# Rotary projections and cosine products ahead of the conditioning scores and masks in the first two steps of a pair's body

**Trace summary.** The page is one execution under the profiler, slowest core; times in us unless marked ns, Lnnn a source line. Parts: engine busy times, 40 slices in busy tenths (PEclk is TensorE's granted clock), DMA queues, the critical chain, the costliest instruction groups (busy, mean ns, idle before and its releaser), DMA issues.

```text
span 754.6 us, 11454 instructions
## 1 busy us (share of the span) xinstructions
PE 667.8 (89%) x3288; PEld 475.4 (63%) x3289; DVE 486.3 (64%) x1720; ACT 311.6 (41%) x1001; POOL 265.8 (35%) x264
## 2 busy tenths in 40 slices
PE   5797798989999899888869999999888779999987
PEld 4466677666876677666625666566455457677765
DVE  4536785378865888465655677877456865657554
ACT  2535564377635764455301111111134346363541
POOL 0316563252305331522257777400354402221310
PEclk9599899999999999999989999999999899999999
DMA  8899100000000000202555422111132100000000
GB/s 294 268 386 352 65 2 15 1 2 1 1 0 29 1 1 1 95 0 63 158 146 163 116 54 60 45 42 36 56 91 67 40 1 1 15 0 15 1 15 14
DMA packets 45154, 51.16 MB, mean 68 GB/s; under 512 B 8325, under 2 KB 37769, under 8 KB 44848
## 3 DMA queue, kind: packets, MB, share of 16 engines
q1 hardware_dynamic: 39504, 43.09, 17.1%
q0 software_dynamic: 4896, 6.47, 3.3%
q10 hardware_dynamic: 704, 0.99, 0.4%
HBM read 34.91 MB, written 16.52 MB: 68 GB/s over the span
## 4 chain that ended last, share of the span: by engine, by line
PE 58%; DVE 18%; ACT 8%; issue 8%; POOL 5%; DMA 3%; DVEq 0%; SPq 0%; ACTq 0%; POOLq 0%
PE bank L1171 10%; PE bank L433 7%; PE bank L1206 5%; PE bank L456 4%; PE bank L1797 4%; PE bank L467 4%; PE bank L381 3%; PE bank L354 2%; PE bank L326 2%; POOL experts_w_w L1367 2%; ACT experts_w_w L2083 2%; PE bank L1829 2%; PE bank L422 2%; DVE experts_w_w L1999 2%; DVE ffn_qT L664 2%
## 5 line engine op out<-in xcount | busy, mean ns | idle before, releaser
L1171 PE MATMUL bank<-experts_w_w,xT 128*128 x184 | 89.3, 609 | 2.0 <-DVE xT L1213 2.0
L913 POOL TENSOR_TENSOR swapped<-swapped,const 128x512 f32<-128x512 f32 x40 | 51.0, 1280 | 78.4 <-ACT swapped L853 78.2
L433 PE MATMUL bank<-normedT,ffn_wq_wo 128*128 128x256 f32 x256 | 65.6, 404 | 0.0
L918 POOL TENSOR_TENSOR kv_new<-kv_new,kv_old 128x512 f32<-128x512 f32 x32 | 33.3, 1040 | 87.6 <-DVE kv_old L753 87.6
L814 ACT ACTIVATE probs<-probs,neg_max 128x128 f32<-128x128 f32 x128 | 49.8, 390 | 34.1 <-DVE neg_max L592 33.9
L467 PE MATMUL bank<-ffn_wq_wo,ffn_oT 128*128 128x256 f32 x256 | 61.0, 381 | 0.7 <-ACT ffn_oT L895 0.7
L433 PEld LDWEIGHTS bank<-normedT,ffn_wq_wo 128*128 128x128 f32 x256 | 50.5, 202 | 13.6 <-issue 7.0
L814 ACT ACTIVATE kv_new<-kv_new,kv_old 128x128 f32<-128x128 f32 x128 | 49.8, 390 | 17.0 <-DVE kv_old L615 16.3
L1171 PEld LDWEIGHTS bank<-experts_w_w,xT 128*128 128x128 f32 x184 | 33.9, 196 | 28.1 <-issue 27.0
L467 PEld LDWEIGHTS bank<-ffn_wq_wo,ffn_oT 128*128 128x128 f32 x256 | 46.3, 190 | 7.4 <-ACT ffn_oT L895 1.7
L456 PE MATMUL bank<-probsT,ffn_v 128*128 128x512 f32 x64 | 33.9, 611 | 14.5 <-DVE probsT L619 14.5
(11 more groups left out here) (278 smaller groups left out, 1528.4 us busy)
## 6 DMA issues: line engine op xcount, KB each, us to landing
routed_rows<-kv_old SPq DMA_DIRECT2D x17, 512.0 KB, 7.9
experts_w_w<-in_w SPq DMA_DIRECT2D x16, 512.0 KB, 10.7
ffn_wq_wo<-in_w SPq DMA_DIRECT2D x8, 512.0 KB, 5.9
x_in<-routed_rows SPq DMA_DIRECT2D x23, 128.0 KB, 2.1
expert_rows<-cond_v_masked SPq DMA_DIRECT2D x23, 128.0 KB, 1.7
ffn_wq_wo<-in_wq SPq DMA_DIRECT2D x1, 2048.0 KB, 11.7
ffn_wq_wo<-in_wo SPq DMA_DIRECT2D x1, 2048.0 KB, 16.9
x_in<-in_x SPq DMA_DIRECT2D x4, 256.0 KB, 3.2
```

What stands on the lines that cost most here:

```text
L433: last = nc.tensor.matmul(b[:, i * 256:(i + 1) * 256], w, xnT[:, k, :], start=(k == 0), stop=(k == KC - 1))
L913: g.tensor_tensor(sw, sw, sin_b.unsqueeze(1).broadcast_to([P, 4, P]), ALU.mult).then_inc(sin_ready, 1)
L918: g.tensor_tensor(pr, pr, cinv[:, n % 3, :].unsqueeze(2).broadcast_to([P, 4, P]), ALU.mult)\
L1171: last = te.matmul(b[:, :], rowsT[:, k % 2, q, :], w13[:, w, bass.ds(e, 1), q, :], start=(q == 0), stop=(q == KC - 1))
```

**Old kernel.**

| | before |
|---|---|
| median of 3 runs | 751.3 us (744.0 to 756.89) |
| profiled execution | 756.41 us, span 754.6 us |
| mean granted TensorE clock | 0.952 |
| TensorE busy | 667.8 us (89%) |
| VectorE busy | 486.3 us (64%) |
| ScalarE busy | 311.6 us (41%) |
| GpSimd busy | 265.8 us (35%) |

**Reference program.**

```python
def _L0_cond_ref(hidden_states, attention_precision, Wq, Wk, Wv, Wo):
    ...
    scores = jnp.einsum('bhqd,bhkd->bhqk', q, k) / np.sqrt(HEAD_DIM)
    causal = jnp.tril(jnp.ones((s, s), dtype=bool))
    scores = jnp.where(causal, scores, jnp.finfo(scores.dtype).min)
    attn = jax.nn.softmax(scores, axis=-1)
    ...
        def apply_rope(x, cos, sin):
            x1, x2 = jnp.split(x, 2, axis=-1)
            return jnp.concatenate([x1 * cos - x2 * sin, x2 * cos + x1 * sin], axis=-1)
        def attention(x, wq, wk, wv, wo):
            b, s, _ = x.shape
            q = (x @ wq).reshape(b, s, H, HD)
            k = (x @ wk).reshape(b, s, KV, HD)
            v = (x @ wv).reshape(b, s, KV, HD)
            ...
            q = apply_rope(q, cos, sin)
            k = apply_rope(k, cos, sin)
            ...
            scores = jnp.einsum('bqhd,bkhd->bhqk', q, k) / np.sqrt(HD)
            ...
        attn_out = attention(rmsnorm(hidden_states, norm1_w), wq, wk, wv, wo)
        h = hidden_states + attn_out
        out = h + moe(rmsnorm(h, norm2_w), gate_w, w1, w3, w2)
```

**Change tried.** In step 1, TensorE's projections of rotary units 0 and 1 are issued ahead of the first conditioning scores. The diff says `t_ <= 2`, but in step 2 no conditioning scores are due, so TensorE's order differs in step 1 alone, and only in bodies that have both parts (0, 1 and 2). On VectorE, in step 2, the cosine products of units 2 and 3 are issued ahead of the second conditioning mask (bodies 0 to 2) and of the tail's product with the norm weights (bodies 1 to 3). VectorE's order in step 1 is as it was: the first mask, then the tail's norm, then the cosine products of units 0 and 1. ScalarE and GpSimd are untouched.

```diff
--- before.py
+++ after.py
@@ -546,9 +546,12 @@
                 if t_ == 0 and it == -1:
                     pe.wait_ge(consts_loaded, 16)
                     pe.wait_ge(cond_w_loaded, 64)
+                if ffn and t_ <= 2:
+                    for r in ropes_of(t_):
+                        pe_rope_proj(it, r)
                 if cond and v in (0, 2, 4, 6):
                     pe_cond_scores(it + 1, v // 2)
-                if ffn:
+                if ffn and t_ > 2:
                     for r in ropes_of(t_):
                         pe_rope_proj(it, r)
                 if ffn and 0 <= u < NU:
@@ -772,13 +775,16 @@
                     places_dve()
                     dve_cond_keys(0)
                     nc.vector.wait_ge(cond_w_loaded, 64)
+                if ffn and t_ == 2:
+                    for r in ropes_of(t_):
+                        dve_rope_cos(it, r)
                 if cond and 0 <= v < NU:
                     dve_cond_mask(it + 1, v)
                 if cond and not ffn and 0 <= v - lag < NU:
                     dve_cond_inv(it + 1, v - lag)
                 if tail and t_ > 0:
                     dve_tail(it - 1, t_)
-                if ffn:
+                if ffn and t_ != 2:
                     for r in ropes_of(t_):
                         dve_rope_cos(it, r)
                 if ffn and 0 <= u < NU:
```

**After the run.** The changed kernel took 762.46 us (median of 4 runs, 762.43 to 763.0) against 753.69 us of the kernel before (4 runs, 744.0 to 756.89): ratio 1.02, 95% interval 1.0115 to 1.0285. A second set gave 760.34 us (10 runs, 755.47 to 763.2) against 751.12 us (19 runs), ratio 1.0101, interval 1.0064 to 1.0137. The first ratio goes by the two quicker of its four runs of the kernel before, as the two slower ones count as disturbed, so the second set is the better measure. A ratio here is not the quotient of the two medians: in the second set the change makes the kernel 9.2 us slower by the medians and 7.6 us by the ratio (4.8 to 10.3 us by its interval).

What follows compares the result with a forecast made beforehand. It took the head of each pair's body to be bound by a loop over four engines, not by TensorE for long. Losses of 0.5, twice 0.8 and 0.4 us, 2.5 us together, gave 754 us, range 747 to 760.

Steps and rivals of the forecast that it cites:

- a loss of 2.5 us: Heads of the four bodies together: 0.8 us for each middle body, 0.5 us for the first, 0.4 us for the last.
- the mechanism by which the new order delays the first ffn scores: Body head: cosine products wait for ScalarE's swaps, the second mask follows them, its banks free late; L445 0.8 us late.
- the head of body 1: Key adds end near 157.3, second mask near 161.0, TensorE reaches L445 near 163.9 instead of 163.06: 0.8 us late.
- 0.8 us as the price of a middle body: Each of the two middle bodies loses 0.8 us, the delay with which TensorE reaches the first scores (L445).
- 0.5 us as that of the first: The first body, which has no tail, loses 0.5 us.
- the sum: Losses at the heads of four bodies, 0.5, 0.8, 0.8 and 0.4 us, 2.5 us together.

**Why the prediction was wrong.**

The prediction was 754 us, in a range of 747 to 760 us, from a loss of 2.5 us; the first set of runs measured 762.46 us against 753.69 us, a second and larger one 760.34 us against 751.12 us (ratio 1.0101, 1.0064 to 1.0137). The direction, and the mechanism by which the new order delays the first ffn scores, were right; the price of the order was too small, and a second price, that of the clock, was left out.

A body below is one pass of the loop over pairs; the change acts in four, 0 to 3. Its head goes from the value projections to the first ffn scores. A filler is a matmul whose result is overwritten, put into a wait of TensorE; the experiments with fillers had them in bodies 1 to 3 and none in body 0.

**Main cause.** VectorE's new order in step 2 puts the cosine products of the query units, which wait for ScalarE's swaps, ahead of the second conditioning mask. The mask ran in the shadow of those swaps before; now it ends 3.1 us later against the body's start (16.42 us behind it in body 1, 13.28 us before), and TensorE stands still 1.35 us for the banks that it reads. With this half of the change alone the kernel took 759.64 us against 750.59 us (ratio 1.0088, 1.0047 to 1.0129); with the other half, TensorE's order, alone 752.87 us (1.0031, 0.9993 to 1.0069). The loss has two parts of about the same size: some 4 us of order, and some 3 to 5 us of a lower granted clock behind the new waits.

**What held: the head of body 1.** The prediction put the key adds at 157.3 us, the end of the second mask at 161.0 us and the first ffn scores at 163.9 us, 0.8 us late. The trace has the adds ended at 157.29 us, the mask ended at 161.13 us and the scores started at 163.89 us, 0.83 us later than before. In body 3 it expected 0.4 us and the trace shows 0.25 us.

**First step that failed: 0.8 us as the price of a middle body, and 0.5 us as that of the first.** The sum ended at the first ffn scores. The whole of body 1, measured where no slow clock falls into it, took 82.35 us before and 83.57 us after (82.33 and 83.55 us with fillers in both): 1.2 us. TensorE's order gives 0.51 us of it (82.86 us alone) and VectorE's 0.7 us (83.03 us alone, with fillers). The delay is 0.82 us at the first ffn scores, 1.23 us at the first value products (L456, the product of the probabilities with the values) and 1.22 us at the next body's start, so what the sum left out lies between the first two. There the projection of the next query unit stands behind the scores that waited for the mask's banks, so ScalarE's swap of it waits for the projection and no longer for the add. ScalarE in body 1, first before, then after:

```profile
162.50 0.59 ACT L852 ACTIVATE swapped<-bank 64x512 f32<-64x512 f32 x1 [2.17 <-DVE ffn_qT L671]
```

```profile
164.09 0.59 ACT L858 ACTIVATE swapped<-bank 64x512 f32<-64x512 f32 x1 [1.28 <-PE bank L433]
```

That swap is 1.6 us late, and the chain that ended last goes through it in the changed kernel. "TensorE reaches the ffn scores 0.8 us late" was true and yet not the price.

The same reading at the first value products, between traces with equally much slow clock up to there, gives 1.4 us in body 2 (27.9 us behind the body's start before, 29.4 us after, with fillers in both; each half of the change alone gives 0.7 us) and 1.1 us in body 0 (31.2 and 32.3 us). Body 0's 1.1 us is all VectorE's: with TensorE's order alone it is as before (31.2 us). In its head TensorE of the changed kernel waits even longer for the mask's banks:

```profile
69.92 1.13 PE L381 MATMUL bank<-cond_kT_masked,cond_qT 32*128 32x256 f32 x8 [1.79 <-DVE kv_old L606]
```

So the order costs about 1.1, 1.2, 1.4 and 0.3 us in bodies 0 to 3, 4.0 us together, where the sum had 0.5, 0.8, 0.8 and 0.4 us. About 2.8 us of it are VectorE's and 1.2 us TensorE's.

**Second step that failed: the sum had no term for the clock.** It treated TensorE's waits in the head as time only. In the changed kernel's body 2, waits of 0.96, 1.01 and 1.35 us between 238 and 245 us were followed by a granted clock of 0.50 (1.2 GHz) from about 245 to 252 us; a projection took 3.78 us in place of 1.99 us, and the head 21.64 us in place of 18.86 us. Keeping TensorE busy in such waits, the order untouched, brought the changed kernel from 760.34 to 755.19 us and VectorE's order alone from 759.64 to 755.71 us. The two kernels of each pair ran in different sets; by the ratios, each to the kernel before of its own set (750.59 or 751.12 us), the gains are 3.0 and 3.6 us. In body 1, where the clock had not fallen, the fillers changed nothing (83.57 and 83.55 us), so what they gave back is clock and not order. The traces agree: in the five traces without fillers the clock fell in 5 of the 10 heads of bodies 1 and 2, in the three with fillers in none of 6. The mean granted clock says the same: 0.961 over 31 runs of the kernel before, 0.953 over 10 runs of the changed one, 0.959 over 10 runs of it with the waits filled.

Body 0, which has no fillers, shows a slow stretch as well. It took 87.78 and 87.76 us in two traces with VectorE's old order, and 90.54, 90.55 and 90.57 us in three of the five with the new one: 1.1 us of order, and the rest in a second slow stretch of 3.4 us, some 34 us into the body, that the first two do not have. The clock differed otherwise in the other two (88.90 and 92.55 us) and in the trace of the kernel before (92.62 us), so that the new order brings on this stretch is not shown.

The Trainium skill, page "TensorE: Matmul & The Clock Gate", section "What's actually happening", describes a gate that passes half of the clock pulses or all of them by how busy the array has been of late. The two levels in this case's stretches, 0.50 and 1.00, agree.

**The range.** It was set by the spread of the times before, 744 to 757 us. Much of that spread is the same clock: a run of the kernel before with a mean granted clock of 0.977 took 743.67 us and one with 0.952 took 756.70 us. The range therefore held the noise but no room for a change that makes slow stretches more frequent.

**What stays open.** The heads of body 1 and body 2 have nearly the same waits, and in both traces of the changed kernel the clock fell in body 2 and not in body 1. What decides that is not shown. A slow stretch in one trace proves little by itself: with TensorE's order alone, body 3, whose order is as before, had one of 6.8 us and took 89.75 us, against 87.63 us in the kernel before. The kernel before gained nothing measurable from fillers (750.18 against 750.59 us), so fewer waits, not fillers as such, are what it has over the changed one. The 5.0 us between the two kernels with fillers exceed the order's 4.0 us by 1.0 us; whether that is clock, for instance a slow stretch at 257 to 261 us in the changed one, or noise is not shown.

**What to carry to other kernels.**

In a queue that runs in order, work that waits for another engine's answer costs nothing only behind the work that could fill the wait; moving it forward exposes the wait and delays whatever holds a buffer that a third engine wants. Price such a change over the whole loop body, to the point where the next body starts, and not at the first landmark. Price each kind of body by itself: here the first one, taken for the cheaper, cost 1.1 us by the order alone. On TensorE count several short waits close together as a risk for its clock as well: here waits of about 1 us each cost about as much through the clock as through the order.

**What the runs showed of the hardware.**

- In body 2's head no single wait of TensorE was longer than 1.35 us, and still the granted clock fell to 0.50 behind a group of them (0.96, 1.01 and 1.35 us between 238 and 245 us in the changed kernel).
- Executions of one and the same kernel, the one before, differ by 13 us (743.67 to 756.95 us over 31 runs), lower mean clock going with longer time, though not strictly (752.52 us at 0.965, 749.73 us at 0.960).
- A filler, one 512-column matmul in fp32, which the timeline lists as two instructions, took 1.02 us at full clock and in body 1 left the time as it was (83.55 against 83.57 us).
